# Weight loads moved to GpSimd's DMA queue, drains before semaphore signals, and four weight buffers in the FFN instead of two

## The edit

Three things. All loads of `wsv` and `wst` are issued by GpSimd (`eng=G`) and so go through the software DMA queue; the loads of `wsk`, `wsq` and `x_t` stay on SyncE. `emit_ffn` rotates through four buffers of `wst`. In the layer norms, the feature maps, `split_sbuf2`, `state_update`, the score evacuation and the output norm, VectorE runs a drain and the drain signals the semaphore; three further drains stand between instructions. `group_cb`, which no caller passed, goes.

```diff
 # emit_ln (the same in emit_wo_ln2 and emit_ln4_store)
-                ev_stats = sV.inc(i_st)
+                ev_stats = sV.inc(V.drain())
...
-                    ev_ap[tb] = sV.inc(i_ap)
+                    ev_ap[tb] = sV.inc(V.drain())
 # emit_vproj
                     return load(dst.rearrange("p (hl o) -> p hl o", hl=2),
                                 sc_wv[ic, :, :, g * 512:(g + 1) * 512],
-                                s_wv[buf], ev=gate)
+                                s_wv[buf], ev=gate, eng=G)
 # fmap; likewise split_sbuf2 and, twice, state_update
-                ev = sV.inc(i_m)
+                ev = sV.inc(V.drain())
 # emit_evac
                                                OP.mult, OP.subtract)
+                        V.drain()
                     wait(V, ev_sc[cb])
...
-                    ev_evac[cb] = sV.inc(i_l)
+                    ev_evac[cb] = sV.inc(V.drain())
 # the output norm of emit_attn
-                hs[h]["on"] = sV.inc(i_g)
+                hs[h]["on"] = sV.inc(V.drain())
 # emit_wo_ln2
-                                 s_wt[buf], ev=st8["wst_gate"][buf])
+                                 s_wt[buf], ev=st8["wst_gate"][buf], eng=G)
...
+                    V.drain()
-                ev_x2 = sV.inc(i_r)
+                ev_x2 = sV.inc(V.drain())
 # emit_ffn
-                        buf = (fb * NIC + ic) % 2
+                        buf = (fb * NIC + ic) % 4
...
-                                 s_wt[buf], ev=st8["wst_gate"][buf])
+                                 s_wt[buf], ev=st8["wst_gate"][buf], eng=G)
 # emit_ln4_store
+                    V.drain()
-                ev_out = sV.inc(i_o)
+                ev_out = sV.inc(V.drain())
```

More of the change, by code:

```diff
@@ L458, in emit_ln @@
                     V.drain()
-                    i_st = V.tensor_scalar(rstd4[:, tb:tb + 1],
-                                           stat[:, tb * 2 + 1:tb * 2 + 2],
-                                           EPS, None, OP.add)
-                ev_stats = sV.inc(i_st)
+                    V.tensor_scalar(rstd4[:, tb:tb + 1],
+                                    stat[:, tb * 2 + 1:tb * 2 + 2],
+                                    EPS, None, OP.add)
+                ev_stats = sV.inc(V.drain())
                 wait(S, ev_stats)
@@ L471, in emit_ln @@
                 for tb in range(TB):
[L472 to L476, removed]
-                    ev_ap[tb] = sV.inc(i_ap)
+                    V.tensor_scalar(wbuf[:, tb * D:(tb + 1) * D],
+                                    src[:, tb * D:(tb + 1) * D],
+                                    stat[:, tb * 2:tb * 2 + 1],
+                                    rstd4[:, tb:tb + 1], OP.subtract, OP.mult)
+                    ev_ap[tb] = sV.inc(V.drain())
                 wait(T, st8["lnf_free"])
@@ L626, in fmap @@
                 wait(V, read_gate)
-                i_m = V.scalar_tensor_tensor(dst_f32, bank2[:, 0:512],
-                                             fmb[:, idx2:idx2 + 1], f1b,
-                                             OP.add, OP.mult)
-                ev = sV.inc(i_m)
+                V.scalar_tensor_tensor(dst_f32, bank2[:, 0:512],
+                                       fmb[:, idx2:idx2 + 1], f1b,
+                                       OP.add, OP.mult)
+                ev = sV.inc(V.drain())
                 last_fmap_mult[0] = ev
@@ L676, in split_sbuf2 @@
                 wait(V, gate)
-                i_l = V.tensor_tensor(lo, src_f32, hi, OP.subtract)
-                return eh, sV.inc(i_l)
+                V.tensor_tensor(lo, src_f32, hi, OP.subtract)
+                return eh, sV.inc(V.drain())
             def state_update(h, ev_kv):
@@ L682, in state_update @@
                 wait(V, ev_kv)
-                i_a = V.tensor_tensor(st_f[:, sl], st_f[:, sl], pb[5][:, 0:128],
-                                      OP.add)
-                ev_a = sV.inc(i_a)
+                V.tensor_tensor(st_f[:, sl], st_f[:, sl], pb[5][:, 0:128],
+                                OP.add)
+                ev_a = sV.inc(V.drain())
                 wait(S, ev_a)
@@ L688, in state_update @@
                 wait(V, evh)
-                i_l = V.tensor_tensor(st_lo[:, sl], st_f[:, sl], st_hi[:, sl],
-                                      OP.subtract)
-                return sV.inc(i_l)
+                V.tensor_tensor(st_lo[:, sl], st_f[:, sl], st_hi[:, sl],
+                                OP.subtract)
+                return sV.inc(V.drain())
             def finish_o(tap):
@@ L782, in emit_evac @@
                     V.drain()
[L783 to L786, removed]
-                    ev_evac[cb] = sV.inc(i_l)
+                    V.tensor_tensor(sm_lo[:, cb * 128:(cb + 1) * 128],
+                                    smst[0:128, 0:128],
+                                    sm_hi[:, cb * 128:(cb + 1) * 128],
+                                    OP.subtract)
+                    ev_evac[cb] = sV.inc(V.drain())
                 def emit_o(cb):
@@ L866, in emit_attn @@
                 V.drain()
-                i_g = None
                 for cb in range(TB):
-                    i_g = V.tensor_scalar(on_f32[:, cb * 128:(cb + 1) * 128],
-                                          pb[6][:, cb * 128:(cb + 1) * 128],
-                                          gn_r[:, cb:cb + 1], None, OP.mult)
-                hs[h]["on"] = sV.inc(i_g)
+                    V.tensor_scalar(on_f32[:, cb * 128:(cb + 1) * 128],
+                                    pb[6][:, cb * 128:(cb + 1) * 128],
+                                    gn_r[:, cb:cb + 1], None, OP.mult)
+                hs[h]["on"] = sV.inc(V.drain())
                 pipe["pending_o"] = h
@@ L936, in emit_wo_ln2 @@
                     V.drain()
-                    i_r = V.tensor_tensor(x_t[:, tb * D:(tb + 1) * D],
-                                          x_t[:, tb * D:(tb + 1) * D], blk,
-                                          OP.add)
-                ev_x2 = sV.inc(i_r)
+                    V.tensor_tensor(x_t[:, tb * D:(tb + 1) * D],
+                                    x_t[:, tb * D:(tb + 1) * D], blk, OP.add)
+                    V.drain()
+                ev_x2 = sV.inc(V.drain())
                 st8["wbuf_free"] = ev_x2
@@ L1016, in emit_ln4_store @@
                     V.drain()
-                    i_o = V.tensor_tensor(blk, x_t[:, tb * D:(tb + 1) * D],
-                                          blk, OP.add)
-                ev_out = sV.inc(i_o)
+                    V.tensor_tensor(blk, x_t[:, tb * D:(tb + 1) * D], blk, OP.add)
+                    V.drain()
+                ev_out = sV.inc(V.drain())
                 ev_dma = store(out_d[t * TILE:(t + 1) * TILE, :].rearrange(
@@ L1024, in emit_ln4_store, with emit_tile @@
                 st8["wbuf_free"] = ev_dma
-            def emit_tile(xsrc_d, t, phase2, tap, group_cb=None):
+            def emit_tile(xsrc_d, t, phase2, tap):
                 ev_x = load(x_t.rearrange("p (tb i) -> p tb i", tb=TB),
@@ L1054, in emit_tile @@
                     if h % HG == 0 and h > 0:
-                        if group_cb is not None:
-                            group_cb(h // HG - 1)
                         ev_v[h // HG] = emit_vproj(h // HG, ev_lnf)
```

## The program it belongs to

```python
# attention, per head, dk = 128
q, k, v = proj(wq), proj(wk), proj(wv)
q = (q @ fq1_w.T + fq1_b) * (q @ fq2_w.T + fq2_b)
k = (k @ fk1_w.T + fk1_b) * (k @ fk2_w.T + fk2_b)
# chunks of 64; kv = exclusive cumulative sum of k^T v over the chunks
inter = qc @ kv
s = tril(qc @ kc.T); intra = s @ vc
o = (inter + intra); o = o * rsqrt(mean(o*o) + EPS) * norm_w
return o @ wo.T
# ffn
soft = sigmoid(pweight) - sigmoid(nweight)
weight = einsum('oin,n->oi', soft, exps * sigmoid(mask_weight)) * scale
return input @ weight.T + bias
# layer; x is (4, 4096, 2048) float32
x = x + layernorm(attn(layernorm(x)))
x = x + layernorm(ffn(layernorm(x)))
```

## Where the time went without the edit

| | before |
|---|---|
| time, median of 2 runs | 9740.66 us (9735.94 to 9745.37) |
| profiled execution, its own time | 9287.35 us |
| span of its slowest core | 9285.8 us (8 cores: 9182.1 to 9285.8) |
| PE busy | 6349.7 us, 68% |
| DVE busy | 2340.5 us, 25% |
| ACT busy | 1237.5 us, 13% |
| POOL busy | 170.3 us, 2%, 138 instructions |
| mean granted TensorE clock | 0.81 to 0.815 |
| hardware DMA queue q1 | 839.42 MB, 31.4% of 16 engines |
| software DMA queue q0 | 100.68 MB, 4.2% of 16 engines |

### One profiled run, no edit

One profiled execution on the slowest core, in us unless ns is written; L12 is line 12 of the kernel. 1 busy time (PEld: TensorE's weight loads), 2 busy tenths in 40 slices (PEclk: granted clock), 3 DMA queues, 4 the chain that ended last, 5 costly groups with the idle time before them and its releaser, 6 DMA issues.

```text
span 9285.8 us, 84728 instructions; the slowest of 8 cores (9182.1 to 9285.8 us)
## 1 busy us (share of the span) xinstructions
PE 6349.7 (68%) x31242; PEld 3273.2 (35%) x31754; DVE 2340.5 (25%) x4178; ACT 1237.5 (13%) x2077; POOL 170.3 (2%) x138
## 2 busy tenths in 40 slices
PE   3310003878778787888875888875888876888877
PEld 3310001333333343444432444432444432444432
DVE  2236764121111211222122222122222221222221
ACT  2223331010010101111000111100111100111100
POOL 1210000000000000000000000000000000000000
PEclk6655556989989898888887888887888888888888
DMA  8965554434434343323213232112333212323212
GB/s 227 232 172 177 177 176 137 111 86 109 123 100 109 88 115 110 78 77 80 65 54 107 77 85 78 60 57 93 77 85 90 57 59 92 82 73 81 72 62 81
DMA packets 680206, 945.55 MB, mean 102 GB/s; under 512 B 38139, under 2 KB 628603, under 8 KB 649083
## 3 DMA queue, kind: packets, MB, share of 16 engines
q1 hardware_dynamic: 655068, 839.42, 31.4%
q0 software_dynamic: 24736, 100.68, 4.2%
HBM read 839.30 MB, written 100.67 MB: 101 GB/s over the span
## 4 chain that ended last, share of the span: by engine, by line
PE 55%; DMA 19%; DVE 13%; issue 6%; ACT 5%; DVEq 3%; SPq 0%; POOL 0%; ACTq 0%; POOLq 0%
PE pb L179 18%; PE pb L180 17%; PE pb L181 17%; DMA wsv<-sc_wv 4%; DMA wst<-sc_wf 4%; DVE x_t L361 3%; DMA wbuf<-nw 2%; DVEq L779 1%; ACT wbuf L348 1%; PE pb L489 1%; DMA wbuf<-pw 1%; DMA sc_wq<-lnf_hi 1%; DMA sc_wk<-lnf_hi 1%; DMA wsq<-sc_wk 1%; DVE mv L454 1%
## 5 line engine op out<-in xcount | busy, mean ns | idle before, releaser
L179 PE MATMUL pb<-wsv,lnf_hi 128*128 128x512 bf16 x1984 | 776.3, 391 | 152.2 <-DVE v_lo L193 74.6
L180 PE MATMUL pb<-wsv,lnf_hi 128*128 128x512 bf16 x2016 | 790.2, 392 | 27.8 <-DVE lnf_lo L502 17.6
L181 PE MATMUL pb<-wsv,lnf_lo 128*128 128x512 bf16 x2016 | 791.9, 393 | 3.8 <-issue 2.6
L266 PE MATMUL pb<-id128f_s,x_t 128*128 128x128 f32 x256 | 57.5, 418 | 836.3 <-DVEq L365 836.3
L489 PE MATMUL pb<-id128f_s,wbuf 128*128 128x128 f32 x768 | 190.7, 424 | 631.4 <-DVE wbuf L472 570.3
L179 PE MATMUL pb<-lnf_hi,wsk 128*128 128x512 bf16 x1532 | 588.2, 384 | 31.6 <-DMA wsk<-sc_wk 27.3
L179 PE MATMUL pb<-lnf_hi,wsq 128*128 128x512 bf16 x1520 | 581.8, 383 | 26.6 <-DMA wsq<-sc_wk 23.3
L181 PE MATMUL pb<-lnf_hi,wsq 128*128 128x512 bf16 x1520 | 579.9, 382 | 2.7
L180 PE MATMUL pb<-lnf_lo,wsk 128*128 128x512 bf16 x1512 | 579.0, 383 | 0.2
L180 PE MATMUL pb<-lnf_lo,wsq 128*128 128x512 bf16 x1484 | 567.8, 383 | 0.8
L181 PE MATMUL pb<-lnf_hi,wsk 128*128 128x512 bf16 x1468 | 560.5, 382 | 1.3
(11 more groups left out here) (177 smaller groups left out, 9222.7 us busy)
## 6 DMA issues: line engine op xcount, KB each, us to landing
wsv<-sc_wv SPq DMA_DIRECT2D x1024, 256.0 KB, 3.5
wbuf<-pw SPq DMA_DIRECT2D x64, 1024.0 KB, 5.4
wbuf<-nw SPq DMA_DIRECT2D x64, 1024.0 KB, 4.7
wst<-sc_wo SPq DMA_DIRECT2D x256, 256.0 KB, 2.9
wst<-sc_wf SPq DMA_DIRECT2D x256, 256.0 KB, 2.9
wbuf<-wq SPq DMA_DIRECT2D x16, 1024.0 KB, 10.1
sc_wq<-lnf_hi POOLq DMA_DIRECT2D x16, 1024.0 KB, 12.8
wbuf<-wk SPq DMA_DIRECT2D x16, 1024.0 KB, 9.9
```

Source lines behind the costliest of these rows:

```text
L179: T.matmul(out, lT_hi, r_hi, start=start, stop=False, tile_position=tp)
L180: T.matmul(out, lT_hi, r_lo, start=False, stop=False, tile_position=tp)
L181: return T.matmul(out, lT_lo, r_hi, start=False, stop=stop, tile_position=tp)
L266: e = T.transpose(pb[pbase + bk][:, jj * 128:(jj + 1) * 128], src_f32[:, ic * 128:(ic + 1) * 128], id128f[:])
```

## On the chip

The kernel now needs 1.1% less time.

| | before | changed |
|---|---|---|
| time, median of all executions timed together | 9722.42 us (10) | 9638.26 us (11) |
| ratio of the undisturbed executions | | 0.9893, 95% interval 0.9849 to 0.9937 |
| span of the slowest core, profiled | 9285.8 us | 9208.4 us |
| median of the cores' spans, die 0 and die 1, profiled | 9235.8 and 9227.6 us | 9170.6 and 9174.8 us |
| ScalarE's wait ahead of the 16 FFN evacuations, slowest core | 858.9 us | 744.8 us |

By the ratio of the timed executions, which is for the slowest core, the change makes the kernel about 1.1% faster; the medians of the profiled cores fall by 65 and 53 us, 0.6 to 0.7%.

What follows compares the result with a forecast made beforehand. TensorE's matmuls were taken to bound the kernel in the stages that stream weights. Minus 70, minus 25, plus 20 and plus 50 us made about 25 us less: 9715 us, range 9600 to 9920 us.

Steps and rivals of the forecast that it cites:

- the head weights: Loads of wsk and wsq: with wsv off SyncE's queue, they no longer wait behind its gates, 25 us off.
- the software queue: v projection: wsv loads through GpSimd land in 6.2 us, needed after about 7.0 us; 20 us added for late loads.
- The FFN term: FFN weight loads: four buffers instead of two remove most of TensorE's 79.0 us of stops, 70 us off.
- The time that a load has: At 389 ns a matmul, three steps give an FFN load about 14 us and a wsv load about 7.0 us.
- The drains: VectorE: about 450 drains at 0.07 to 0.12 us on TensorE's path add 40 us, layer norms 10 us.
- The strongest way to the other side: v projection: wsv landing in 9 us costs 1024 loads about 512 us, giving 10250 us; slower by over 2%: 0.19.

## Review

### Why the prediction was right about no big change, and which of its terms were wrong

**The main cause of the measured outcome** is the rotation of the FFN's weights through four buffers instead of two. That line alone took the median spans of the two dies from 9236 and 9228 us to 9105 and 9108 us (ratio of the timed runs 0.9824, interval 0.9785 to 0.9862), and the median over all dies at the usual clock from 9225.1 to 9108.5 us, 117 us. The added drains alone cost 52 us by the same measure, and the move of the loads to GpSimd's queue gained nothing. The two together make minus 65 us; the changed kernel is 50 us under the kernel before over all dies and 65 and 53 us in the profiled execution, with the measured ratio 0.9893 (interval 0.9849 to 0.9937).

**The forecast of the whole** was 25 us less, no change that matters, with 9600 to 9920 us as the range. The measured median of 9638.26 us lies in it, and the direction was right. That it lies there says little: single executions of the kernel before alone reach from 9270.11 to 9853.44 us, further apart than the ends of the range. The size was at least two times too small: 50 to 60 us by the spans, about 1.1% or 100 us by the ratio of the timed runs. That the sum came out even so near is luck in part: three of its terms were too small, and two of those, the head weights and the software queue, had opposite signs and cancelled.

**The FFN term** was mis-sized: minus 70 us forecast, minus 117 us measured. It was read from the 79.0 us in which the slowest core's TensorE was recorded as waiting for these weights. The stage itself, read from ScalarE's wait for the sixteen blocks, was 848.4 us with two buffers and 735.0 us with four (medians of the cores), 113 us less. The recorded wait missed part of it, because a matmul's record of 0.38 us reaches beyond the start of the next one, 0.22 us later: after the last matmul before a wait, 0.16 us of every gap is booked as busy. Core 1, which has a record of every matmul of the FFN, shows the whole account: its 131 recorded waits are 84.3 us, with 0.16 us more for each they are 105 us, and its sixteen blocks take 795 us from first to last matmul where the slowest core of the kernel with four buffers takes 687 us. The slowest core lacks some records of matmuls, which is part of why it shows only 79.0 us.

**The time that a load has** was worked out with the wrong length of a step. The prediction took 389 ns, the mean duration of a matmul, as the distance between two. The distance is 215 ns, so that the three steps of twelve matmuls are 7.7 us and not 14, and the three steps of six in the v projection 3.9 us and not 7.0. That the FFN stalled at all with two buffers is only understood with this: one step is 2.6 us, and a load needs 3.3 to 3.5 us from its gate to its first matmul. The kernel with three buffers, which gives a load two steps, proved it: its spans are 121 to 126 us shorter, as much as with four.

**The software queue** was forecast to land a `wsv` load in 6.2 us, by the 2.7 us between a 1 MB load and a 1 MB store. It landed in 3.4 us, as before; the issue grew, from 518 to 713 ns. The store's extra time was no measure of the queue. Had the load taken 6.2 us, the true budget of 3.9 us would have made the v projections stall at every load; the too long load and the too long budget hid each other. Even so the term was too small, plus 20 us: with the loads on GpSimd ScalarE's wait at the v projections was 1536.0 us, with them put back on SyncE 1462.4 us (medians of the cores), 74 us more. On SyncE TensorE's recorded waits for `wsv` were 19.1 to 72.6 us, by core; on GpSimd they were 66.4 to 89.4 us, so that all cores became like the slower ones.

**The release of the head weights** was forecast at minus 25 us, from the 27.3 us of recorded waits for `wsk`; another 23.3 us of waits for head weights in `wsq`, in the line beside it on the page, were left out. With those loads merely issued ahead of the v projection's gated ones, all on SyncE, dies at the usual clock were some 70 us faster, and in the changed kernel the wait at the k projections was 84 us shorter than with the loads put back on SyncE. The cause was right and its size three times larger: loads that wait at a gate held up those behind them in the same queue. The v projections took this gain back. The likely reason is the longer issue of the `wsv` loads, with a budget of 3.9 us for a load that lands 3.4 us after its issue; no run changes the issue time alone. That the head loads, now in flight beside the `wsv` loads, slow them down is the other candidate, and it is less likely: with the head loads issued early on SyncE, ScalarE waited no longer at the v projections on the four cores whose clock was low in the last tile only (1480.0 us against 1480.9 us on the same cores before).

**The drains** were forecast at plus 50 us and cost 52 us alone (45 and 62 us in the profiled execution). That the total is right is luck: the single price of 0.07 to 0.12 us fits neither kind. The closing drain costs almost nothing, 0.02 to 0.03 us: TensorE started 0.15 us after the end of the evacuation's last instruction without it and 0.17 us with it. The drain put between the first two instructions costs 0.22 us, since they used to overlap by 0.08 us; 192 of those are 42 us, beside 47.1 us more of TensorE's wait. The reading of the gap itself was at fault: 0.07 us is what lies between two instructions that have a drain, not what the drain adds. That drains in the feature maps and the state update hide is consistent with this, since the two waits that rose, at the evacuations and at the layer norms, add up to 56 us; no run tried those drains by themselves.

**The strongest way to the other side**, a software queue that lands in 9 us and costs 512 us, did not come: 3.4 us was measured.

### What to carry to other kernels

Work out how far ahead a load must be issued from the starts of consecutive matmuls in a timeline, never from their mean duration; then count buffers so that the steps in between exceed the time from gate to first use, here 3.3 to 3.5 us against 2.6 us a step. Keep ungated loads ahead of gated ones in an in-order queue: here reordering them on the same queue made the kernel some 70 us faster (three dies), where the second queue gained nothing. The change with four buffers and early head loads together, and without the drains, was not run. A stage's gain is better read from how long the next engine waits for its end than from the recorded waits within it, if nothing ahead of that wait was changed too.

### What the hardware showed that was not expected

- A load of 256 KB in rows of 1 KB lands about as fast through the software queue as through the hardware queue (`wsv` 3.4 against 3.5 us, `wst` 3.0 to 3.3 against 2.9 us), with 711 to 713 ns of issue against 518 ns. In the FFN, where it could be seen in full, each wait for a load was 0.39 us longer. The packets became fewer: 385304 against 680206 in all, for the same 945.6 MB.
- A drain between two VectorE instructions that would overlap costs 0.22 us; a drain behind the last one, ahead of a semaphore that another engine waits for, 0.02 to 0.03 us.
- An execution can have a granted clock of 0.80 on all cores, with 0.79 instead of 0.91 in one early stretch on the slowest core (on four others the lower clock came in the last tile, 0.76 instead of 0.87 on core 3), and take about 100 us longer than dies at 0.81 with the same kernel. Its cause was not found.
